# Last group of a four-stage kernel: final expert output in two halves of positions around the gate, second attention in rows

### What does this kernel compute?

```python
x = x + L0(x)                      # masked attention pooling
x = x + L1(x)                      # one of 8 subject matrices
# L2: one selected dense pair of 5 and two shared ones, mixed by a gate read off token 0
s0 = relu(x @ swi[0]) @ swo[0];  s1 = relu(x @ swi[1]) @ swo[1]
eo = relu(x @ wi[type]) @ wo[type]
w = softmax(relu(concat(eo[:, 0], s0[:, 0], s1[:, 0]) @ g1) @ g2)
x3 = x + eo * w[:, 0] + s0 * w[:, 1] + s1 * w[:, 2]
# L3: attention of (x3 + embed[stage]) over the side tensor
p = softmax((x3 + embed[stage]) @ side.T)
x = x3 + p @ side
```

### What was edited?

In the last group only:

- The four output chunks of the last expert are taken out of the middle and done in two halves of positions (0 to 63 in the old bank, 64 to 127 in `fb`), 24 matmuls of 256 columns where there were 12 of 512. The first half and part of the second go ahead of the gate; the rest stands between and behind the gate's two products.
- The first shares of all four samples come from ScalarE into a tile of their own (`share0`); VectorE adds the other two shares and x2 in `x3_last`. Scores are the sum of three products: `emb_in`, `share0`, `x3_last`.
- x3 is turned into rows (positions on partitions) by products with the identity (`rows_of_mix`) and copied by ScalarE to `x3n`; GpSimd has no part any more.
- The exponentials are transposed undivided. The result comes in rows, and one operation on VectorE multiplies it by the reciprocal of the sum and adds x3. Samples 2 and 3 get their sums from a VectorE reduction instead of ScalarE's accumulator.
- The store goes out in three parts (samples 0 and 1, 2, 3), and the host turns the last group's output.

```diff
-            return (fb, hb[0], hb[1], hb[2])[b] if last(g) else kb
-
-        def tail_mixed(g, b, e):
-            return EX * GS * g.n + (EX - 1) * (b - b % 2) + 2 * (e - 1) + b % 2 + 1
+
+            return hb[b] if last(g) else kb
+
+
+
+        POSITIONS = (slice(0, S // 2), slice(S // 2, S))
+
+        def gate_bank(g):
+            return acc_of(g, EX - 2) if last(g) else kb
+
+        def rows_bank(g, b):
+
+            return (kb, acc_of(g, EX - 2), acc_of(g, EX - 1), fb)[b]
...
-                for half in HALVES:
-                    sp.wait_ge(out_rdy, GS * (g.n + 1) + half.stop)
-                    store(g, half)
+                for samples in (HALVES[0], one(2), one(3)):
+                    sp.wait_ge(out_rdy, GS * (g.n + 1) + samples.stop)
+                    store(g, samples)
...
-                for b in (0, 2):
-                    pool.wait_ge(x3_sb, tail_mixed(g, b + 1, EX - 1))
-                    nc.gpsimd.tensor_tensor(qt[:, b:b + 2, :], x3t[:, b:b + 2, :], x2t[g.p][:, b:b + 2, :],
-                                            ALU.add).then_inc(qt_sb, 1)
+                pass
...
+            def expert_out_early(g):
+                e, acc = EX - 1, acc_of(g, EX - 1)
+                act.wait_ge(early_ps, 1)
+                act.wait_ge(x3_sb, EX * GS * g.n)
+                nc.scalar.copy(eo[:, e, :, 0:1], acc[:, :, 0:1]).then_inc(token0_sb, 1)
+                nc.scalar.copy(eo[:, e, :, 1:S // 2], acc[:, :, 1:S // 2]).then_inc(early_sb, 1)
+
+            def expert_out_late(g):
+                act.wait_ge(hid_used, CH * (g.n + 1))
+                nc.scalar.copy(eo[:, EX - 1, :, POSITIONS[1]], fb[:, :, POSITIONS[1]]).then_inc(eo_sb, 1)
+
+            def copy_rows(g, b):
+                act.wait_ge(rows_ps, b + 1)
+                nc.scalar.copy(x3n[:, b, :], rows_bank(g, b)[:, b, :]).then_inc(x3n_sb, 1)
+
+            def exp_last(g, b):
+
+                act.wait_ge(nmax2_sb, GS * g.n + b + 1)
+                nc.scalar.activation(p2[:, b, :], back_bank(g, b)[:, b, :], ACT.Exp,
+                                     bias=nmax2[:, b:b + 1]).then_inc(p2_sb, 1)
...
+                expert_out_late(g)
                 act.wait_ge(gw_sb, g.n + 1)
-                for b in (2, 3):
-                    nc.scalar.activation(x3t[:, b, :], eo[:, 0, b, :], ACT.Identity,
-                                         scale=gw[:, b, 0:1]).then_inc(share0_23_sb, 1)
+                for b in range(GS):
+                    nc.scalar.activation(share0[:, b, :], eo[:, 0, b, :], ACT.Identity,
+                                         scale=gw[:, b, 0:1]).then_inc(share0_sb, 1)
                 exp2(g, one(0))
                 exp2(g, one(1))
                 copy_p2t(g, one(0))
+                copy_rows(g, 0)
+                exp_last(g, 2)
                 copy_p2t(g, one(1))
-                exp2(g, one(2))
-                exp2(g, one(3))
+                exp_last(g, 3)
+                copy_rows(g, 1)
                 copy_p2t(g, one(2))
+                copy_rows(g, 2)
                 copy_p2t(g, one(3))
+                copy_rows(g, 3)
...
+            def mix1(g, b):
+
+                nc.vector.scalar_tensor_tensor(out=x3_last[:, b, :], in0=eo[:, 1, b, :], scalar=gw[:, b, 1:2],
+                                               in1=x2t[g.p][:, b, :], op0=ALU.mult, op1=ALU.add).then_inc(mix1_sb, 1)
+
+            def mix2(g, b):
+                dve.wait_ge(mix1_sb, b + 1)
+                dve.wait_ge(early_sb, 1)
+                dve.wait_ge(eo_sb, EX * (g.n + 1))
+                nc.vector.scalar_tensor_tensor(out=x3_last[:, b, :], in0=eo[:, 2, b, :], scalar=gw[:, b, 2:3],
+                                               in1=x3_last[:, b, :], op0=ALU.mult, op1=ALU.add).then_inc(mix2_sb, 1)
+
+            def sum_last(g, b):
+                dve.wait_ge(p2_sb, GS * g.n + b + 1)
+                nc.vector.tensor_reduce(sum2[:, b:b + 1], p2[:, b, :], AX, ALU.add).then_inc(sum_sb, 1)
+                dve.wait_ge(sum_sb, b - 1)
+
+            def rec_last(g, b):
+                dve.wait_ge(p2_sb, GS * g.n + b + 1)
+                nc.vector.reciprocal(rec2[:, b:b + 1], sum2[:, b:b + 1]).then_inc(rec2_sb, 1)
+
             def result_last(g, b):
+
                 dve.wait_ge(pv_ps, GS * g.n + b + 1)
-                dve.wait_ge(qt_sb, g.n + 1 + b // 2)
-                nc.vector.tensor_tensor(out_sb[:, g.n * GS + b, :], back_bank(g, b)[:, b, :], qt[:, b, :],
-                                        ALU.add).then_inc(out_rdy, 1)
+                dve.wait_ge(x3n_sb, b + 1)
+                dve.wait_ge(rec2_sb, GS * g.n + b + 1)
+                nc.vector.scalar_tensor_tensor(out=out_sb[:, g.n * GS + b, :], in0=back_bank(g, b)[:, b, :],
+                                               scalar=rec2[:, b:b + 1], in1=x3n[:, b, :], op0=ALU.mult,
+                                               op1=ALU.add).then_inc(out_rdy, 1)
...
-                def pair_shares(b, e):
-                    for i in (b, b + 1):
-                        if e == 1:
-                            dve.wait_ge(*((share0_01_sb, i + 1) if b == 0 else (share0_23_sb, i - 1)))
-                            dve.wait_ge(eo_sb, EX * (g.n + 1))
-                        else:
-                            dve.wait_ge(x3_sb, tail_mixed(g, i, e - 1))
-                        add_share(g, i, e, x3t)
-
                 gate1(g)
                 gate2(g)
                 gate3(g)
-                for b in (0, 1):
-                    nc.vector.tensor_scalar(x3t[:, b, :], eo[:, 0, b, :], gw[:, b, 0:1], None,
-                                            ALU.mult).then_inc(share0_01_sb, 1)
-                pair_shares(0, 1)
-                pair_shares(0, 2)
-                pair_shares(2, 1)
+                mix1(g, 0)
+                mix1(g, 1)
+                mix2(g, 0)
+                mix2(g, 1)
+                mix1(g, 2)
                 max2(g, one(0))
+                mix2(g, 2)
                 max2(g, one(1))
-                pair_shares(2, 2)
-                norm2(g, one(0))
-                norm2(g, one(1))
+                mix1(g, 3)
+                mix2(g, 3)
+                rec_last(g, 0)
                 max2(g, one(2))
+                rec_last(g, 1)
                 max2(g, one(3))
-                norm2(g, one(2))
-                norm2(g, one(3))
-                for b in range(GS):
-                    result_last(g, b)
+                result_last(g, 0)
+                sum_last(g, 2)
+                rec_last(g, 2)
+                result_last(g, 1)
+                sum_last(g, 3)
+                rec_last(g, 3)
+                result_last(g, 2)
+                result_last(g, 3)
...
+            def outp_part(g, k, half):
+
+                e, c, at = EX - 1, (EX - 1) * FC + k, POSITIONS[half]
+                bank = (acc_of(g, e), fb)[half]
+                if k == 0 and half == 0:
+                    pe.wait_ge(eo_sb, EX * g.n + e - 1)
+                if k == 0 and half == 1:
+
+                    pe.wait_ge(x2_sb, GS * (g.n + 1))
+                pe.wait_ge(hl_sb, (CH - FC) * g.n + c + 1 - FC)
+                hh = h_hi[c % NH][:].rearrange("p (b s) -> p b s", b=GS)[:, :, at]
+                hl = h_lo[c % NH][:].rearrange("p (b s) -> p b s", b=GS)[:, :, at]
+                nc.tensor.matmul(bank[:, :, at], swo_h[:, e - 1, k, :], hh, start=k == 0, stop=False)
+                nc.tensor.matmul(bank[:, :, at], swo_l[:, e - 1, k, :], hh, start=False, stop=False)
+                m = nc.tensor.matmul(bank[:, :, at], swo_h[:, e - 1, k, :], hl, start=False, stop=k == FC - 1)
+                if half == 1:
+                    m.then_inc(hid_used, 1)
+                elif k == FC - 1:
+                    m.then_inc(early_ps, 1)
...
-                    if c >= LAG:
+                    if c >= LAG and not (last(gm) and c - LAG >= CH - FC):
...
+                for k in range(FC - 1):
+                    outp_part(g, k, 0)
+                outp_part(g, 0, 1)
+                outp_part(g, FC - 1, 0)
+                outp_part(g, 1, 1)
                 gate1(g)
+                outp_part(g, 2, 1)
                 gate2(g)
+                outp_part(g, 3, 1)
                 pe.wait_ge(ld_kt[g.p], 16 * (g.turn + 1))
                 pe.wait_ge(ld_emb[g.p], 16 * GS * (g.turn + 1))
                 for b in range(GS):
-                    scores = back_bank(g, b)[:, b, :]
-                    nc.tensor.matmul(scores, emb_in[g.p][:, b, :], kt[g.p][:, b, :], start=True, stop=False)
-                    nc.tensor.matmul(scores, x2t[g.p][:, b, :], kt[g.p][:, b, :], start=False, stop=False)
+                    nc.tensor.matmul(back_bank(g, b)[:, b, :], emb_in[g.p][:, b, :], kt[g.p][:, b, :],
+                                     start=True, stop=False)
 
                 def scores_of_mix(b):
-                    pe.wait_ge(x3_sb, tail_mixed(g, b, EX - 1))
```

(106 more changed lines are left out.)

### What did one profiled run look like?

The page is one execution under the profiler, slowest core; times in us unless marked ns, Lnnn a source line. Parts: engine busy times, 40 slices in busy tenths (PEclk is TensorE's granted clock), DMA queues, the critical chain, the costliest instruction groups (busy, mean ns, idle before and its releaser), DMA issues.

```text
span 222.7 us, 5092 instructions
## 1 busy us (share of the span) xinstructions
PE 212.4 (95%) x1341; PEld 186.3 (84%) x1341; DVE 144.1 (65%) x485; ACT 122.7 (55%) x312; POOL 55.0 (25%) x87
## 2 busy tenths in 40 slices
PE   7799999999999999999999999999999999999844
PEld 3569888998899889998899889998899889987743
DVE  4535773888549863887458863986468861847373
ACT  2447644667556745666457654666457653465231
POOL 2046002350152304160232305060233202230020
PEclk9969999999999999999999999999999999999975
DMA  4999891703069501985079503982167403040101
GB/s 122 337 401 371 290 327 47 235 8 42 1 215 366 133 0 50 324 297 36 4 243 380 80 0 99 333 251 24 47 244 275 47 0 115 29 47 1 50 0 49
DMA packets 18225, 32.96 MB, mean 148 GB/s; under 512 B 2778, under 2 KB 3938, under 8 KB 18210
## 3 DMA queue, kind: packets, MB, share of 16 engines
q1 hardware_dynamic: 15712, 28.59, 36.4%
q0 software_dynamic: 1920, 3.94, 10.9%
q10 hardware_dynamic: 578, 0.26, 0.4%
HBM read 30.68 MB, written 2.10 MB: 147 GB/s over the span
## 4 chain that ended last, share of the span: by engine, by line
PE 90%; DVE 3%; DMA 2%; SPq 2%; issue 1%; ACT 0%; DVEq 0%
PE hb L893 14%; PE ab L943 13%; PE ab L950 7%; PE ab L952 7%; PE ab L951 7%; PE hb L929 7%; PE hb L930 7%; PE hb L928 7%; PE kb L987 3%; PE kb L974 3%; PE fb L887 3%; PE fb L879 2%; DMA xt_in<-in_xt 2%; PE kb L962 2%; PE kb L980 1%; PE fb L868 1%
## 5 line engine op out<-in xcount | busy, mean ns | idle before, releaser
L659 DVE SCALAR_TENSOR_TENSOR h_lo<-hb,h_hi 128x512 fp32r<-128x512 f32 x64 | 43.2, 687 | 19.8 <-ACT h_hi L433 19.7
L433 ACT ACTIVATE h_hi<-hb 128x512 fp32r<-128x512 f32 x64 | 37.4, 595 | 24.0 <-PE hb L930 23.1
L943 PEld LDWEIGHTS ab<-h_sel,wo_in 128*128 128x128 f32 x256 | 32.8, 191 | 2.1
L943 PE MATMUL ab<-h_sel,wo_in 128*128 128x128 f32 x256 | 33.7, 275 | 0.0
L893 PE MATMUL hb<-x2t,wi_in 128*128 128x128 f32 x256 | 33.2, 280 | 0.0
L893 PEld LDWEIGHTS hb<-x2t,wi_in 128*128 128x128 f32 x256 | 30.9, 192 | 0.7
L360 POOL TENSOR_TENSOR x2l<-x2t,x2h 128x512 fp32r<-128x512 f32 x8 | 10.5, 1316 | 76.8 <-ACT x2h L426 76.8
L928 PE MATMUL hb<-x2h,swi_h 128*128 128x512 f32 x64 | 28.4, 444 | 0.0
L950 PE MATMUL ab<-h_hi,swo_h 128*128 128x512 f32 x64 | 27.1, 424 | 0.0
L952 PE MATMUL ab<-h_lo,swo_h 128*128 128x512 f32 x64 | 25.4, 397 | 0.0
L929 PE MATMUL hb<-x2l,swi_h 128*128 128x512 f32 x64 | 25.4, 396 | 0.0
(11 more groups left out here) (175 smaller groups left out, 362.7 us busy)
## 6 DMA issues: line engine op xcount, KB each, us to landing
wi_in<-in_wi SPq DMA_DIRECT2D x32, 256.0 KB, 3.9
wo_in<-in_wo SPq DMA_DIRECT2D x32, 256.0 KB, 5.0
x_in<-in_x SPq DMA_DIRECT2D x8, 256.0 KB, 6.0
kt<-in_sidet SPq DMA_DIRECT2D x8, 256.0 KB, 5.5
side_in<-in_side SPq DMA_DIRECT2D x8, 256.0 KB, 5.8
emb_in<-in_embed POOLq DMA_DIRECT2D x32, 64.0 KB, 3.1
xt_in<-in_xt SPq DMA_DIRECT2D x7, 256.0 KB, 5.8
wsub<-in_subj_wt POOLq DMA_DIRECT2D x28, 64.0 KB, 3.5
```

What stands on the lines that cost most here:

```text
L433: nc.scalar.activation(dst, flat(hb[c % NH]), ACT.Relu).then_inc(h_sb, 1)
L659: nc.vector.scalar_tensor_tensor(out=h_lo[c % NH][:], in0=flat(hb[c % NH]), scalar=0.0, in1=h_hi[c % NH][:].bitcast(F32), op0=ALU.max, op1 ...
L943: m = nc.tensor.matmul(acc[:, b, :], wo_in[g.p][:, b, k, :], h_sel[c % NH][:, b, :], start=k == 0 and b == 0, stop=k == FC - 1, skip_group ...
```

### How long did it take before?

| | |
|---|---|
| time before, median of 3 (lowest, highest) | 221.97 us (221.38, 222.06) |
| profiled execution: its own time, its span | 224.37 us, 222.7 us |
| busy share of the span: PE, PEld, DVE, ACT, POOL | 95%, 84%, 65%, 55%, 25% |
| chain that ended last: PE, DVE, DMA | 90%, 3%, 2% |
| mean granted TensorE clock | 0.973 |

### Faster or slower?

The kernel now needs 1.6% less time.

| | before | after |
|---|---|---|
| median (lowest to highest) | 222.01 us (221.38 to 222.26) | 218.52 us (218.16 to 220.09) |
| ratio, 95% interval | | 0.9841 [0.9801, 0.9880] |
| profiled execution: its own time, its span | 224.37 us, 222.7 us | 218.76 us, 216.7 us |
| mean granted TensorE clock in it | 0.973 | 1.000 |

What follows compares the result with a forecast made beforehand. TensorE bounds up to the last output chunk, then a chain through all engines. Gate 0.5, mix and maxima 1.8, divisions 1.7, less 1.1 for rows and clock, gain 2.9 us: 219.1 us, between 217.8 and 220.8.

Steps and rivals of the forecast that it cites:

- The gate: Last group's gate: 18 of 24 half matmuls ahead of it instead of 12 whole ones; first addition about 0.5 us earlier.
- Mix and maxima: Last group's mix: one share goes from VectorE to ScalarE, maxima are drawn forward; gain 1.8 us, estimated from the order.
- The divisions: Last group's softmax: division beside GpSimd's addition and a step per sample before the transpose disappear; 1.7 us (0.78, three of 0.29).
- Rows and clock: Last group's end: x3 passes, scores, copies and falling TensorE clock, some 25 passes of 0.21 us, give back 1.1 us.
- The other side: Slower case: clock falls right behind the gate, 44 passes take 9.3 us from 210.9, time 222.5 us; chance of slower 0.03.

### Why was the prediction right?

The forecast was 2.9 us off the time before, and 3.5 us were measured. The direction, the size and the place were right. The terms were less exact than their sum: the mix was booked too high, the gate too low, and rows and clock as too dear; that these errors nearly cancelled is luck.

**The main cause.** The last group's back runs alone, as one chain through all engines, and the change made that chain shorter: from the last attention products of the group before to the end it took 18.75 us and takes 14.31 us in the traces. The largest piece that traces and times both show is the softmax that is no longer divided before its transpose. With the division put back, and all four divisions ahead of the first result, that stretch grew by 1.77 us to 16.08 and the median was 220.94 us, against 218.52 us with the change; the shortest executions of the two, 219.77 and 218.16 us, differ by 1.61. Leaving GpSimd's additions out of the old kernel shortened the stretch of its trace by 2.10 us, in part because the clock fell later, but the times by only 0.5 us (ratio 0.9979 [0.9949, 1.0009]). The steps matter more than the clock: the old kernel, with products whose results nobody reads put in its gaps to hold TensorE's clock at 1.00, came to 17.13 us. That still is 2.82 us more than the new one at the same clock; 0.97 of them are VectorE's delays beside GpSimd.

**The gate, forecast 0.5 us.** Six half products behind the gate's first matmuls let it start earlier. With whole chunks put back alone the stretch grew by 0.77 us. The pitch of a half (from one start to the next) was forecast as 0.12 to 0.14 us; the trace has 0.117, against 0.234 for a whole chunk product, so cutting them in two cost nothing. Six halves at the forecast pitch are 0.7 to 0.8 us, so the forecast's own numbers gave the measured gain and its 0.5 us did not follow from them. The Trainium skill, "TensorE: Matmul & The Clock Gate", section "Back-to-back issue gap", gives about N/2.4 + 2.5 ns at the full clock for N columns as the gap of an isolated matmul, an estimate of 109 ns for 256 and 216 ns for 512: the proportion agrees with the trace, which is about 8% above in both. The same section of the Trainium skill gives 131 ns for 512 columns in a sustained stream of weight loads and matmuls; this trace, with 234 ns, does not show that.

**Mix and maxima, forecast 1.8 us.** This term was mis-sized; it was estimated from the new order, and no row had its price. From the gate's weights to the first maximum the traces have 2.49 us before and 1.49 us after, a gain of 1.00 us. About half of it is not the new order but the end of sharing: an addition of a share on VectorE took 814 ns beside GpSimd's addition, where the median was 347, and none was above 347 once GpSimd's additions were left out of the old kernel. The slow one started 0.09 us after GpSimd's and ended 0.14 us after it. The Trainium skill, "SBUF — State Buffer", section "Who interferes with whom", says that a VectorE instruction with two SBUF inputs contends with a GpSimd instruction that reads SBUF, and that the one that comes second is blocked for the whole of the other; the trace agrees. The new order of the mix alone was not tried. The start of the first transpose, forecast 2.5 to 3 us earlier, came 2.57 us earlier, counted from the attention products of the group before.

**The divisions, forecast 1.7 us.** The division put back into the new kernel measured 1.77 us. The forecast's sum (0.78 + 3 x 0.29, 1.65) came near it by luck: that run has no GpSimd beside VectorE, and four divisions of 0.29 are 1.16 us. The divisions do not add up sample by sample; each delays a transpose, the transposes delay the next scores in TensorE's queue, and the last transpose comes 1.76 us later. Of the first division's 0.78 us, 0.50 were again the sharing with GpSimd: without it the multiplication took 0.28 us.

**Rows and clock, forecast 1.1 us given back.** This step failed. It had two parts. The rows were forecast among some 25 passes of 0.21 us that bound the end. They took 0.11 us each, and without the 16 of them and their copies the stretch was only 0.60 us shorter, since two thirds of their 1.8 us fill time in which TensorE would otherwise wait for maxima, exponentials and copies. The clock was forecast to fall to 0.50 as early as before. It stayed at 1.00: between 210 and 214 us TensorE was busy for 4.00 of 4.00 us. It did not need the rows for that: without them it was 1.00 as well, up to 216 us, with TensorE busy for 1.87 us between 212 and 214 us. With the divisions put back it was 1.00 up to 216 us too, so no single part of the change that was tried holds it up. That the shorter chain itself did, with less waiting between its products, is argued: it fits the old kernel without GpSimd's additions, whose chain was shorter by 0.97 us ahead of the first transpose and whose clock was 0.66 between 214 and 216 us, against 0.51. In the old kernel TensorE worked 0.58 us between 212 and 214 us, and from 214 on its clock was 0.50 to 0.51 (1.2 GHz); holding it up there was worth 1.62 us of that trace and a ratio of 0.9940 [0.9906, 0.9974]. So the clock was booked as a cost of the change and was a gain. The forecast carried the old clock over to a tail whose gaps it had itself predicted to shrink.

**Why the spans differ by 6.0 us and the times by 3.5.** The profiled execution of the old kernel was 2.36 us longer than its median, that of the new one 0.24. 1.56 us of the spans' difference lie ahead of the changed part, where the old kernel's clock was 0.91 over the first 20 us. The tail's 4.44 us still are 0.95 more than the medians show. 0.39 of them come back outside the span: an execution of the new kernel takes 2.06 to 2.09 us more than its span, one of the old kernel about 1.7. In the old kernel the same came of leaving out GpSimd's two additions and nothing else (2.10 to 2.18 us), so it goes with them; what the time is spent on no trace shows. For the other 0.56 us there is an estimate: the mean granted clock was 0.973 in the old kernel's profile, and 0.983 and 0.986 in the medians of two later sets of 29 and 22 executions of it. The first 20 us make 0.008 of that gap (0.09 of 20 us in 222.7), and the remaining 0.002 to 0.005 of 222 us are 0.4 to 1.1 us. That this is the rest is likely, not shown, for those executions left no trace to read.

**The other side.** The forecast's way to a slower kernel was a clock that falls right behind the gate, with 44 passes of 0.21 us each from 210.9 us and a time of 222.5 us. By its own numbers that ends at 220.2 us, 220.5 with the last addition, 0.2 us behind the old end, and so at 222.2; the 210.9 it did not work out. No trace of a kernel with the change, whole or in part, has it: the clock is 1.00 up to 214 us in all of them.

### What carries over to other kernels?

In a tail with nothing to overlap, count the steps between engines per item, and move whatever scales a row behind the last product; here one division per sample was worth more than its own 0.3 us, since other items queue behind it in order. The granted clock of this tail went with its gaps: when a change closes them, do not carry the old half-speed clock into the forecast, and book passes that go into TensorE's remaining waits at less than their length (here a third). When a queue's order is tuned for one set of steps, changing a step alone can measure the order (2.94 us) and not the step (1.77 us), so an undoing has to bring its own order along.

### What did the runs show of the hardware?

- TensorE's clock fell to half speed although it was never idle for more than 2.3 us in a row: in the kernel before it had worked 0.58 of 2.00 us ahead of the fall. With 14 products of 512 columns that nobody reads in its gaps it stayed at 1.00 in the same stretch.
- VectorE was held up beside GpSimd's additions in two forms of instruction: an addition with two inputs in SBUF (814 ns against 347) and a multiplication by a column of scalars (780 ns against 280 to 290). Each started 0.03 to 0.09 us after the GpSimd addition of 0.72 to 0.76 us and ended 0.09 to 0.14 us after it. A second trace, of the old kernel with its clock held up, has the same two (817 and 780 ns).
- With GpSimd's two additions left out of the old kernel's end, the time of an execution exceeded its span by 2.10 to 2.18 us in place of 1.64 to 1.74. The cause is open.
- An fp32r product of 256 columns with its own weight load kept a pitch of 0.117 us, half the 0.234 us of 512 columns, so halving cost no time at TensorE.
